# Whitening of 32 images on one core: 64x64 tiles on TensorE throughout, all transfers on SyncE's queue, and a quarter of each image shifted by GpSimd

**Trace summary.** How to read it: one execution, slowest core, us unless ns; L and a number is a source line. 1 busy time by engine, 2 the same in 40 slices (tenths; PEclk the granted TensorE clock), 3 DMA queues, 4 the chain that set the end, 5 groups by cost and what they waited for, 6 DMA issues and landing times.

```text
span 497.0 us, 17928 instructions
## 1 busy us (share of the span) xinstructions
PE 438.8 (88%) x7872; PEld 281.2 (57%) x7872; DVE 329.4 (66%) x1043; ACT 342.4 (69%) x450; POOL 56.5 (11%) x108
## 2 busy tenths in 40 slices
PE   3678899999999999999999999999999999978700
PEld 3667766666665666666666656666666656533100
DVE  5886468787877687777777777868687867333000
ACT  5684468787877787878878787878787874445800
POOL 0000001111111110011111111111110011111500
PEclk9885569999999999999999999999999999989955
DMA  8899806999999999999999999999997666666890
GB/s 341 365 422 423 356 3 185 363 357 360 347 306 350 340 353 362 322 370 361 359 344 325 397 382 394 321 367 348 349 335 316 189 193 193 193 191 192 282 273 16
DMA packets 19774, 152.17 MB, mean 306 GB/s; under 512 B 3056, under 2 KB 3056, under 8 KB 3696
## 3 DMA queue, kind: packets, MB, share of 16 engines
q0 software_dynamic: 9952, 75.50, 42.6%
q1 hardware_dynamic: 9744, 75.52, 41.6%
HBM read 75.51 MB, written 75.50 MB: 304 GB/s over the span
## 4 chain that ended last, share of the span: by engine, by line
PE 84%; DVE 3%; DMA 2%; issue 2%; POOL 1%; SPq 1%; ACT 1%; DVEq 0%; POOLq 0%
PE cov_ps L591 33%; PE y_ps L606 30%; PE chain_ps L566 6%; PE chain_ps L562 5%; DMA b_col<-bias 2%; PE shift_ps L525 2%; PE chain_ps L572 2%; DVE transposed L403 1%; PE chain_ps L541 1%; POOL y L272 1%; PE chain_ps L551 1%; ACT image L319 1%; PE chain_ps L574 1%; PE chain_ps L560 1%; PE chain_ps L564 1%
## 5 line engine op out<-in xcount | busy, mean ns | idle before, releaser
L319 ACT ACTIVATE image<-y_ps,y_bias 128x768 f32<-128x768 f32 x192 | 172.1, 899 | 93.0 <-PE y_ps L606 81.4
L403 DVE STREAM_TRANSPOSE transposed<-image 128x384 f32<-128x384 f32 x384 | 213.7, 571 | 13.0 <-issue 2.2
L591 PE MATMUL cov_ps<-transposed 128*64 128x65 f32 x4608 | 188.0, 235 | 10.3 <-DVE transposed L403 7.2
L606 PE MATMUL y_ps<-image,apply_w 64*64 64x384 f32 x1536 | 171.4, 515 | 1.3 <-ACT image L319 1.3
L591 PEld LDWEIGHTS cov_ps<-transposed 128*64 128x64 f32 x4608 | 161.1, 146 | 18.8 <-issue 11.3
L310 ACT ACTIVATE image<-image,shift 128x1152 f32<-128x1152 f32 x128 | 158.1, 1246 | 1.7 <-DMA image<-x 0.7
L562 PEld LDWEIGHTS chain_ps<-yz 32*32 32x32 f32 x576 | 20.4, 104 | 87.1 <-DVE yz L455 59.0
L270 POOL DMA_DIRECT2D y<-image x34 | 19.4, 570 | 415.6 <-ACT image L319 415.6
L455 DVE COPY yz<-chain_ps 64x64 f32<-64x64 f32 x144 | 29.6, 205 | 45.0 <-PE chain_ps L566 38.4
L606 PEld LDWEIGHTS y_ps<-image,apply_w 64*64 64x64 f32 x1536 | 40.6, 132 | 22.3 <-ACT image L319 8.3
L566 PE MATMUL chain_ps<-yz,t_mat 32*32 32x64 f32 x512 | 39.6, 231 | 2.8 <-DVE t_mat L451 2.8
(11 more groups left out here) (61 smaller groups left out, 155.2 us busy)
## 6 DMA issues: line engine op xcount, KB each, us to landing
image<-x SPq DMA_DIRECT2D x63, 1152.0 KB, 10.0
y<-image POOLq DMA_DIRECT2D x31, 1152.0 KB, 9.9
y<-image POOLq DMA_DIRECT2D x62, 576.0 KB, 10.6
image<-x SPq DMA_DIRECT2D x2, 576.0 KB, 4.4
y<-image POOLq DMA_DIRECT2D x3, 384.0 KB, 13.3
y<-image POOLq DMA_DIRECT2D x6, 192.0 KB, 12.7
w_nat<-weight SPq DMA_DIRECT2D x4, 4.0 KB, 10.1
b_col<-bias SPq DMA_DIRECT2D x4, 0.1 KB, 10.3
```

The costliest lines, as they stand in the source:

```text
L319: nc.scalar.activation(xs[slot_of(c, i)][:, :, STRIP * q:STRIP * (q + 1)], y_ps[:, q % 2, :, 0:STRIP], ACT.Identity, bias=y_bias[:, c % 2, ...
L403: nc.vector.transpose(dst, xs[slot_of(c, i)][:, h, of_half:of_half + PIECE // 2]).then_inc(transposed, 1)
L591: ins = nc.tensor.matmul(cov_ps[rows, i, 0:GRAM], xt[q][:, t, 0:WIDE * G], xt[q][:, t, 0:GRAM], start=q == 0 and t < columns, stop=q == IM ...
L606: ins = nc.tensor.matmul(y_ps[out_rows, q % 2, h, 0:STRIP], apply_w[rows, c % 2, i].rearrange("p k g -> p (k g)"), xs[slot_of(c, i)][rows, ...
```

**Starting point.**

- median time, 2 runs: 503.63 us (502.59 to 504.67)
- the profiled execution: 498.94 us, span 497.0 us
- mean granted TensorE clock: 0.931
- TensorE busy (products): 438.8 us, 88%
- TensorE busy (weight loads): 281.2 us, 57%
- ScalarE busy: 342.4 us, 69%
- VectorE busy: 329.4 us, 66%
- GpSimd busy: 56.5 us, 11%
- moved over the span: 152.17 MB, mean 306 GB/s

**Reference program.**

```python
x1 = x.reshape(N, C // G, G, H, W).transpose(0, 2, 1, 3, 4).reshape(N, G, -1)   # G = 32
mean = x1.mean(-1, keepdims=True)
xc = x1 - mean
cov = xc @ xc.transpose(0, 2, 1) / M + EPS * jnp.eye(G)      # M = 8 * 2304
# isqrt_newton_schulz(cov, 10)
normA = jnp.linalg.norm(A.reshape(B, -1), axis=1)[:, None, None]
Y, Z = A / normA, I
for _ in range(10):
    T = 0.5 * (3.0 * I - Z @ Y)
    Y = Y @ T
    Z = T @ Z
decorr = Z / jnp.sqrt(normA)
y = weight1 @ decorr @ xc + bias1
```

**Patch.** TensorE uses 64x64 tiles in every product. A covariance product of 128 rows becomes two of 64 rows, spread over the four tiles; the two accumulators that held two images now hold the two parts of one image, so that the next image's covariance waits until VectorE has copied them out, and the copy has twice the columns. The two images of a pair become one block-diagonal 64x64 matrix: T and Z are 64x64, Y is 64x32, one product instead of two, with 96 columns where there were 64. The 1.5 of the Newton step is no longer in T; VectorE adds 1.5 times the old value when it reads the product. The products that gather the statistics and spread the result are doubled in number and halved in size, and the rough mean is taken from 64 of the 128 rows. Loads (by half rows of an image half, four an image) and stores are all on SyncE's queue, a load of the slot of image n-1 behind the store of image n; weights and bias are loaded from ScalarE's queue. GpSimd adds the shift to the last quarter of each image, where ScalarE did all four.

```diff
+EXTRA[NORM] = 1
...
-CENTRE_AT = (1, 2, 3, 4)
+CENTRE_AT = (1, 2, 3)
...
+YZ = G + Q
...
-        shift_mat = sb("shift_mat", [P, P])
+        shift_mat = sb("shift_mat", [HALF, HALF])
...
-        stats = sb("stats", [P, 2, PAIR, GRAM])
+        stats = sb("stats", [P, PAIR, 2, GRAM])
...
-        yz = sb("yz", [Q, 2, G])
-        t_mat = sb("t_mat", [Q, G])
-        folded = sb("folded", [Q, BLOCKS, G])
+        yz = sb("yz", [Q, YZ])
+        t_mat = sb("t_mat", [Q, PAIR, G])
+        folded = sb("folded", [Q, 2, G])
...
+            def load(n):
+
+                for h in range(HALVES):
+                    for o in range(CENTRE_PARTS):
+                        cols = slice(PIXELS // CENTRE_PARTS * o, PIXELS // CENTRE_PARTS * (o + 1))
+                        if n >= SLOTS and o == 0:
+                            sp.wait_ge(stored[n % SLOTS][h], 16 * (1 + h) * (n // SLOTS))
+                        sp.dma_start(xs[n % SLOTS][:, h, cols], x_v[n, :, h, cols]).then_inc(loaded[n % SLOTS][h][o], 16)
+
+            def store(n, pieces):
+
+                sp.wait_ge(y_read, IMAGE_PIECES * n + pieces.stop + 2)
+                cols = slice(STRIP * pieces.start, STRIP * pieces.stop)
+                slot = xs[n % SLOTS]
+                sp.dma_start(out_v[n, :, 0, cols], slot[:, 0, cols]).then_inc(stored[n % SLOTS][0], 16)
+                for rows, channels in ((slice(0, HALF), slice(HALF, P)), (slice(HALF, P), slice(0, HALF))):
+                    sp.dma_start(out_v[n, channels, 1, cols], slot[rows, 1, cols]).then_inc(stored[n % SLOTS][1], 16)
+
+            for n in range(SLOTS):
+                load(n)
+            for n in range(IMAGES):
+                if n == IMAGES - 1:
+                    for q in range(0, IMAGE_PIECES, 2):
+                        store(n, slice(q, q + 2))
+                else:
+                    store(n, slice(0, IMAGE_PIECES))
+                if 1 <= n <= IMAGES - SLOTS:
+                    load(n - 1 + SLOTS)
             for n in range(SLOTS):
                 for h in range(HALVES):
...
-            def load_next(n):
-
-                for h in range(HALVES):
-                    sp.wait_ge(stored[n % SLOTS][h], 16 * (1 + h) * (n // SLOTS + 1))
-                    sp.dma_start(xs[n % SLOTS][:, h, :], x_v[n + SLOTS, :, h, :]).then_inc(loaded[n % SLOTS][h], 16)
...
-            def store(n, pieces):
...
+            def centre_last(n):
+
+                part = xs[n % SLOTS][:, HALVES - 1, PIXELS - PIXELS // CENTRE_PARTS:]
+                pool.wait_ge(shift_copied, n + 2)
+                pool.wait_ge(loaded[n % SLOTS][HALVES - 1][CENTRE_PARTS - 1], 16 * (n // SLOTS) + 16)
+                nc.gpsimd.tensor_scalar(part, part, shift[:, n % PAIR:n % PAIR + 1], None, ALU.add).then_inc(pool_centred, 1)
...
+                centre_last(n)
...
+                    if n >= PAIR:
+
+                        act.wait_ge(pool_centred, n - PAIR + 1)
...
-                    dve.wait_ge(centred, CENTRES * image(r, c, i) + CENTRE_PARTS * h + of_half // (PIXELS // CENTRE_PARTS) + 1)
+                    of_image = CENTRE_PARTS * h + of_half // (PIXELS // CENTRE_PARTS)
+                    if of_image < ACT_CENTRES:
+                        dve.wait_ge(centred, ACT_CENTRES * image(r, c, i) + of_image + 1)
+                    else:
+                        dve.wait_ge(pool_centred, image(r, c, i) + 1)
...
-                nc.vector.tensor_copy(stats[:, c % 2, i, :], cov_ps[:, i, 0:GRAM]).then_inc(cov_read, 1)
+                nc.vector.tensor_copy(stats[:, i, :, :], cov_ps[:, :, 0:GRAM]).then_inc(cov_read, 1)
...
-                    link(nc.vector.tensor_scalar(yz[:, 0, :], cov[:], HALF_RN, 2.0, ALU.mult, ALU.mult))
+                    link(nc.vector.tensor_scalar(yz[:, 0:G], cov[:], HALF_RN, 2.0, ALU.mult, ALU.mult))
                     link(nc.vector.scalar_tensor_tensor(
-                        out=yz[:, 1, :], in0=yz[:, 0, :], scalar=-0.5, in1=eye15[:], op0=ALU.mult, op1=ALU.add))
+                        out=t_mat[:], in0=yz[:, 0:G].unsqueeze(1).to_broadcast([Q, PAIR, G]), scalar=-0.5, in1=own,
+                        op0=ALU.mult, op1=ALU.mult))
+
+                    link(nc.vector.tensor_tensor(yz[:, G:YZ], t_mat[:].rearrange("p m g -> p (m g)"), eye15[:], ALU.add))
                 elif t == NEXT_0:
-                    link(nc.vector.tensor_copy(yz[:, 0, :], following[:, 0, :]))
+                    link(nc.vector.scalar_tensor_tensor(out=yz[:, 0:G], in0=yz[:, 0:G], scalar=1.5, in1=following[:, 0:G],
+                                                        op0=ALU.mult, op1=ALU.add))
                 elif t < FOLD and (t - NEXT_0) % 2 == 1:
 
-                    link(nc.vector.scalar_tensor_tensor(out=t_mat[:], in0=product, scalar=-0.5, in1=eye15[:],
-                                                        op0=ALU.mult, op1=ALU.add))
+                    link(nc.vector.scalar_tensor_tensor(
+                        out=t_mat[:], in0=product.unsqueeze(1).to_broadcast([Q, PAIR, G]), scalar=-0.5, in1=own,
+                        op0=ALU.mult, op1=ALU.mult))
                 elif t < FOLD:
-                    first = 1 if t == FOLD - 1 else 0
-                    link(nc.vector.tensor_copy(yz[:, first:2], following[:, first:2]))
+                    first = G if t == FOLD - 1 else 0
+                    link(nc.vector.scalar_tensor_tensor(out=yz[:, first:YZ], in0=yz[:, first:YZ], scalar=1.5,
+                                                        in1=following[:, first:YZ], op0=ALU.mult, op1=ALU.add))
...
-                nc.tensor.matmul(shift_ps[:, 0:1], shift_mat[:], shift_sum[:, i:i + 1],
-                                 start=True, stop=True).then_inc(shift_ready, 1)
+                for col in range(2):
+                    ins = nc.tensor.matmul(shift_ps[HALF * col:HALF * (col + 1), 0:1], shift_mat[:], shift_sum[:, i:i + 1],
+                                           start=True, stop=True)
+                ins.then_inc(shift_ready, 1)
...
-                        sums = stats[:, c % 2, i, :]
-                        for a in range(WIDE):
-                            nc.tensor.matmul(chain_ps[rows, C_COV:C_COV + G], mean_part[:, a, :], sums[:, G * a:G * (a + 1)],
-                                             start=a == 0, stop=a == WIDE - 1)
-                        nc.tensor.matmul(chain_ps[rows, C_REST:C_REST + 1], mean_col[:], sums[:, WIDE * G:GRAM], start=True, stop=True)
-                        ins = nc.tensor.matmul(chain_ps[rows, C_OUTER:C_OUTER + G], sums[:, WIDE * G:GRAM].to_broadcast([P, G]),
-                                               mean_col[:], start=True, stop=True)
+                        for e in range(2):
+                            sums = stats[:, i, e, :]
+                            for a in range(WIDE):
+                                nc.tensor.matmul(chain_ps[rows, C_COV:C_COV + G], mean_part[:, a, :], sums[:, G * a:G * (a + 1)],
+                                                 start=e == a == 0, stop=e == 1 and a == WIDE - 1)
+                        for e in range(2):
+                            nc.tensor.matmul(chain_ps[rows, C_REST:C_REST + 1], mean_col[:], stats[:, i, e, WIDE * G:GRAM],
+                                             start=e == 0, stop=e == 1)
+                        for e in range(2):
+                            ins = nc.tensor.matmul(chain_ps[rows, C_OUTER:C_OUTER + G],
+                                                   stats[:, i, e, WIDE * G:GRAM].to_broadcast([P, G]), mean_col[:],
+                                                   start=e == 0, stop=e == 1)
...
-                    for i in range(PAIR):
-                        rows = slice(G * i, G * (i + 1))
-                        y, z, factor = yz[rows, 0, :], yz[rows, 1, :], t_mat[rows, :]
-                        if t == NEXT_0:
-                            ins = nc.tensor.matmul(chain_ps[rows, C_NEXT:C_NEXT + G], y, z, start=True, stop=True)
-                        elif t == FOLD:
-                            ins = nc.tensor.matmul(chain_ps[rows, C_PRODUCT:C_PRODUCT + G], z, w_t[rows, :], start=True, stop=True)
-                        elif (t - NEXT_0) % 2 == 1:
-                            ins = nc.tensor.matmul(chain_ps[rows, C_PRODUCT:C_PRODUCT + G], z, y, start=True, stop=True)
-                        elif t == FOLD - 1:
-                            ins = nc.tensor.matmul(chain_ps[rows, C_NEXT + G:C_NEXT + 2 * G], factor, z, start=True, stop=True)
-                        else:
-                            ins = nc.tensor.matmul(chain_ps[rows, C_NEXT:C_NEXT + 2 * G], factor,
-                                                   yz[rows].rearrange("p m g -> p (m g)"), start=True, stop=True)
+                    y, z, factor = yz[:, 0:G], yz[:, G:YZ], t_mat[:].rearrange("p m g -> p (m g)")
+                    if t == NEXT_0:
+                        ins = nc.tensor.matmul(chain_ps[0:Q, C_NEXT:C_NEXT + G], factor, y, start=True, stop=True)
```

(144 more changed lines are left out.)

**Effect.** Change in run time: +21.1%.

The changed kernel takes 620.78 us (median of 11 runs, 604.59 to 631.5); beside it the kernel before took 504.13 us. The ratio is 1.211, 95% interval 1.202 to 1.220: 21% slower. Both kernels have faster and slower executions, and the ratio compares the faster ones of each, so it is not that of the two medians. The profiled execution took 612.76 us, its span is 611.0 us. The mean granted clock fell from 0.931 to 0.848.

A forecast was written before the change was run, and what follows sets the result against it. TensorE was taken to bound the steady stretch, with DMA close behind. Twelve turns at -0.30 us plus 0.9 us give -2.7 us a pair, cut by DMA to -2; 14 pairs give -28 us: 476 us, from 450 to 520.

The forecast's parts named there:

- TensorE bounds the steady stretch: Steady stretch before the change: TensorE's groups form an unbroken row, 2.07 us a turn, busy 99.16 of 100 us.
- the sum: TensorE's gain for a pair of images: -12 x 0.30 + 0.9 = -2.7 us, which DMA limits to -2 us.
- start-up between tile shapes: TensorE's turn: about 0.7 us goes to changes of shape; one shape should save half, -0.35 us a turn.
- 1.6 ns a column: TensorE's cost per product column, from two chain steps that differ by 32 columns and 0.05 us.
- Gather, spread and the wait for the accumulators: TensorE's added costs: doubled products 0.5 us a pair, waiting for the single accumulator set 0.2 us an image.
- -2.7 us a pair for TensorE in all: TensorE's net change for a pair of images: twelve turns at -0.30 us, plus 0.9 us of added costs.
- DMA cuts the gain: Loads and stores: 9.4 MB a pair on one queue should take about 24 us, leaving -2 us a pair.
- GpSimd has room for the shift: Centring of images: GpSimd can take over one part an image, which took ScalarE 1.25 us.
- ScalarE's part was not on the path: ScalarE loses one 1.25 us centring an image, which was said not to be on the path.
- The strongest way to slower: Covariance: 24 half-depth products without overlap take 1.7 us a piece, +0.5 us x 192, about 600 us; slower overall 0.21.
- -2 us a pair; 14 pairs give -28 us: Whole kernel: the gain for a pair of images after the DMA limit, multiplied by 14 pairs.

**Why the prediction was wrong.**

The main cause of the 21% is that TensorE runs out of instructions. Its program comes to it in blocks of 256 instructions, 16 KB each, over a DMA queue of its own. Splitting each covariance product into two of half depth raised its products and weight loads from 15744 to 24512, and beside the data the blocks did not come at that pace: after 74 us TensorE stood 107 us in 37 pauses, 36 of them exactly at the border between two blocks. With the covariance alone put back in the changed kernel it took 496 us and the pauses 7.4 us; with all instructions kept and the traffic nearly taken away it took 450 us and the pauses 3.9 us. It takes both: many instructions and busy DMA.

A turn below is two steps of the Newton chain, a piece of the covariance and a strip of the output; a pair of images has twelve. The steps of the prediction, one by one:

- *TensorE bounds the steady stretch, at 2.07 us a turn.* Right before the change. After it the supply of instructions is the bound, which no step of the sum had.
- *About 0.7 us of a turn is start-up between tile shapes, and half of it goes with one shape, so 1.72 to 1.77 us a turn.* Right in direction, and too small: a turn between pauses took 1.63 us, 0.44 less. The output fell from 0.81 to 0.73 us, the covariance from 0.85 to 0.79, the two chain steps from 0.41 to 0.11. With the 128-row covariance put back, the chain step behind it cost 0.22 us again, for 0.08. The Trainium skill, TensorEngine Tiling (Array Packing), "Key Properties", says that a switch of the tiling mode drains TensorE; these turns agree. How much of the 0.7 was start-up no run shows; 1.6 ns a column, on which it rests, is too high for the new chain step, whose 96 columns took 0.08 us.
- *Gather, spread and the wait for the accumulators cost 0.9 us a pair; -2.7 us a pair for TensorE in all.* The total came near by luck. With the traffic taken away a pair took 24.1 us, from one first strip of output to the next between 120 and 400 us, where before it took 26.6: 2.5 us less. But twelve turns at 0.44 are 5.3 us, so that all outside them cost about 2.8 us more (an estimate from these numbers), much of it waits for VectorE, which has 20% of the chain of waits there and had 3% before.
- *DMA cuts the gain, to about 24 us a pair.* Not borne out. In the changed kernel DMA fell to a share of 0.82; it cut the gain by delaying the instructions and not the data. With the covariance put back it was at 0.99 and 359 GB/s, and a pair took 26.3 us; whether DMA or VectorE held it there is not shown. (9.4 MB at 357 GB/s are 26.3 us, not 26.2.)
- *GpSimd has room for the shift; ScalarE's part was not on the path.* Right: the shift took 3.2 us a part, 102.5 us in all, and the kernel with the covariance put back ran 3% under the old one with it.
- *The strongest way to slower: the half-depth products do not overlap in the four tiles, 1.7 us a piece, about 600 us.* The time came near, the mechanism was wrong: 24 products of half depth took 0.79 us, less than 12 whole ones. The right way to slower stood in the same numbers: twice the instructions for a piece.

The failed step is thus the one from a shorter turn to a shorter kernel: "-2 us a pair; 14 pairs give -28 us" took every instruction to be at hand. The page before had the data for a warning, 62 packets of 16 KB on the instruction queue, one for 254 TensorE instructions. With 120 TensorE instructions a turn the change asked for one in 1.63 us x 256 / 120 = 3.5 us where one came in 6.8 us.

The trace before held more than that. In each trace, from 120 to 400 us, the time from TensorE's first instruction of a block to the arrival of the next block can be read (worked out from instruction counts and packet times):

| kernel | a block lasts at its quiet turn | the next one comes after: median, longest | pauses after 74 us |
|---|---|---|---|
| before | 6.6 us | 4.5, 5.8 us | 2, 2.1 us |
| before, with the new transfers alone | 6.6 us | 4.9, 7.9 us | 5, 6.4 us |
| changed | 3.5 us | 4.7, 7.3 us | 37, 107.1 us |
| changed, with the old transfers | 3.5 us | 4.8, 8.1 us | 36, 122.6 us |
| changed, with the old covariance | 6.7 us | 5.2, 6.9 us | 7, 7.4 us |
| changed, with little traffic | 3.5 us | 2.2, 3.6 us | 4, 3.9 us |

Beside the full traffic the next block takes 4.5 to 5.2 us in the median, before the change too. A block of 6.6 us covers that nearly always, one of 3.5 us mostly not. In none of these stretches did a block come before TensorE had begun the one ahead of it, so TensorE never held more than the block it worked on and one more.

The size follows from the two traces. After 74 us the pauses add 105 us (107.1 less 2.1). They also lower the granted clock: it fell in or just behind 25 of the 37, after the one at 299 us it was 0.53 for 6 us, and turns took 3.11 us. After 74 us TensorE computed for 120 us at the lower level, for 3 us before; at half speed that loses about (120 - 3) / 2 = 58 us. Together 163 us, of which the shorter turns pay back 49: the span grew by 114. The 49 are the difference, an estimate; with the traffic gone the span was 53 us under the old one.

The transfers are not the cause. Changed alone in the old kernel they gave 498 us, ratio 0.989 (0.971 to 1.007); put back alone in the new one they made it slower, 651 us (ratio to the kernel before 1.285, where the change as a whole has 1.211). How a block is held up (behind which packets, on which engine) was not shown: the trace has the time of its transfer, about 1 us, but not when it was asked for.

**What to carry to other kernels.**

Count instructions as a resource: from TensorE's products and weight loads in a turn work out how long a block of 256 lasts, set that against the time that the next block takes to come under the same traffic, and only then believe a faster turn. Many regular pauses of an engine with "issue" as their cause, while other engines wait for it, ask for a look at the instruction packets; if the pauses begin at a block's border and end at a fixed distance behind an arrival, the cure is fewer and larger instructions. A pause can cost more than itself, since here the clock fell behind most of them.

**What the runs showed of the hardware.**

Beside loads and stores at a DMA share of 0.81 the instruction queue gave TensorE a block of 256 every 6.07 us, 42 instructions a microsecond, and with the traffic at 0.13 one every 4.01 us, at which nearly nothing waited. The next block came a median of 4.5 us after TensorE had begun the one ahead of it in the kernel before, 4.7 us in the changed one, 2.2 us with little traffic. In the kernel before, where a block lasted 6.6 us and the next one took up to 5.8, TensorE had run close to the limit unseen. A block's own transfer took about 1 us, and TensorE went on 1.1 to 1.7 us after its end. Four 64x64 tiles did 24 fp32 products of 65 columns in 0.79 us, 16 ns for each of 48 records, as long as instructions were there. GpSimd took 3.2 us to add a column to 128x1152 fp32, ScalarE 1.25 us.
